# Moving the magnitudes of twelve feed-forward weight panels into the time mix of a fused decoder block

### What does this kernel compute?

```python
x = x + time_and_channel_mix(layernorm(x))       # RWKV block
x = x + cross_attention(layernorm(x), ctx)       # 16 heads, 128 keys
x = x + ffn(layernorm(x))

# time mix: k, v, r from three 512x512 weights, a decaying scan over time, W_out
# channel mix:
k2 = square(relu(xk @ W_key2))                   # 512 -> 2048
x  = x + sigmoid(xr @ W_recept2) * (k2 @ W_value2)

# ffn: ternary weights, so each of w_gate, w_up, w_down (512 x 2048) needs one mean first
scale = 1.0 / clip(mean(abs(w)), 1e-05)
wq = clip(round(w * scale), -1.0, 1.0) / scale
```

### What was edited?

All twelve magnitudes are taken in the time mix: one in each of the chunks 0 to 2, three in chunk 3 and six in chunk 4. `stream` puts their panels ahead of REC. In the channel mix `AFTER_KEY` holds weights only. The sums over panels come after step 4 of the channel mix, the totals at the start of `cm_values(1)`, and the means after step 11. `weight_low(O0)` moves behind the residual sums and their statistics. The load of the context's key weights is issued ahead of the last two early panels.

```diff
-    MAGS_TM = 6
+    MAGS_TM = 3 * NI
...
-    AFTER_KEY = [[("m", 6)], [("w", VAL1)], [("w", KEY3)], [("w", VAL2)], [("m", 7)], [("w", VAL3)], [("m", 8)],
-                 [("m", 9)], [("m", 10)], [("m", 11)], [("w", Q0)], [("w", Q1), ("w", O0)]]
+    AFTER_KEY = [[], [("w", VAL1)], [("w", KEY3)], [("w", VAL2)], [], [("w", VAL3)], [], [], [], [], [("w", Q0)],
+                 [("w", Q1), ("w", O0)]]
...
-            for i in range(6, early + 1):
+            for i in range(6, early - 1):
                 load_raw(i)
 
             sp.wait_ge(*panel_used[CK - RING])
             sp.dma_start(ctx_k[:, :, :], t["w_k"].rearrange("(k p) n -> p k n", p=P)).then_inc(ck_in, 16)
+            for i in range(early - 1, early + 1):
+                load_raw(i)
...
                 if not own:
                     weight_high(next(weights))
-                if c and not own:
+                if c:
                     magnitudes(next(mags))
                 if then < CHUNKS:
                     tm_normalise(then)
                 if c:
                     tm_exponentials(c, 2)
                 tm_receptance(c, 2)
+                if own:
+                    magnitudes(next(mags))
                 tm_highs(nxt, 0)
                 tm_exponentials(c, 3)
+                if own:
+                    magnitudes(next(mags))
                 tm_highs(nxt, 1)
                 tm_receptance(c, 3)
...
             tm_receptance(c, 3)
+            magnitudes(next(mags))
             tm_y_high(c - 1, 1)
+            magnitudes(next(mags))
             tm_y_high(c, 0)
+            magnitudes(next(mags))
             tm_y_high(c, 1)
+            assert next(mags, None) is None
             weight_high(REC)
...
+                if m == KT:
+                    for n in range(3):
+                        dve.wait_ge(mag_done, NI * (n + 1))
+                        v.tensor_reduce(sums[:, n, 4:5], sums[:, n, 0:4], AX_X, ALU.add).then_inc(sums_done, 1)
+                if m == 3 * KT - 1:
+                    mlink = Chain(dve, mean_link)
+                    dve.wait_ge(total_done, 3)
+                    mlink.mark(v.tensor_scalar(mean[:, :, 0], pMean[:, 0:3], 1.0 / (D * INNER), FLOOR, ALU.mult, ALU.max))
+                    mlink.settle()
+                    mlink.mark(v.tensor_scalar(mean[:, :, 2], mean[:, :, 0], 1.0 / 127.0, None, ALU.mult))
+                    v.reciprocal(mean[:, :, 1], mean[:, :, 0]).then_inc(mean_done, 1)
+
             weight_low(Q1)
 
-            dve.wait_ge(total_done, 3)
...
-            weight_low(O0)
...
                         ln_statistics(0, range(a, b), xa_stat)
+            weight_low(O0)
+
             def quantise_up(i):
...
-                    if n == 3 and tt == 2:
+                    if n == 1 and tt == 0:
                         pe.wait_ge(consts_done, 1)
```

More of the change, by code:

```diff
@@ L1317, in _ @@
                     kv_low(0)
[L1319 to L1323, removed]
-            weight_low(Q1)
-            dve.wait_ge(total_done, 3)
[L1327 to L1330, removed]
-            weight_low(O0)
+                if m == KT:
[9 more added lines that the diff above has]
+                    v.reciprocal(mean[:, :, 1], mean[:, :, 0]).then_inc(mean_done, 1)
+            weight_low(Q1)
             def ln_statistics(which, tiles, chain):
```

### What does the profiler show before the change?

How to read it: one execution, slowest core, us unless ns; L and a number is a source line. 1 busy time by engine, 2 the same in 40 slices (tenths; PEclk the granted TensorE clock), 3 DMA queues, 4 the chain that set the end, 5 groups by cost and what they waited for, 6 DMA issues and landing times.

```text
span 474.9 us, 5426 instructions; the slowest of 8 cores (466.7 to 474.9 us)
## 1 busy us (share of the span) xinstructions
PE 394.5 (83%) x1904; PEld 307.4 (65%) x1910; DVE 356.6 (75%) x560; ACT 258.0 (54%) x491; POOL 132.0 (28%) x152
## 2 busy tenths in 40 slices
PE   0589589499696978878999999986996869999996
PEld 0458468388695957756788778745875758854542
DVE  3788899799999999599357643576778894558673
ACT  1969645657384513755534444326229796447652
POOL 2050209021011435680000000008139572352110
PEclk9999789979898989789899999995999799999999
DMA  7772008022052270234055568640553332400001
GB/s 169 261 190 68 1 3 235 1 72 106 1 179 88 53 259 1 78 121 142 36 172 182 175 224 265 200 155 2 177 189 117 138 90 88 179 0 0 23 23 45
DMA packets 26730, 53.51 MB, mean 113 GB/s; under 512 B 1232, under 2 KB 1616, under 8 KB 26704
## 3 DMA queue, kind: packets, MB, share of 16 engines
q1 hardware_dynamic: 26704, 53.18, 34.9%
HBM read 52.12 MB, written 1.05 MB: 112 GB/s over the span
## 4 chain that ended last, share of the span: by engine, by line
DVE 33%; PE 23%; ACT 14%; DMA 14%; issue 9%; POOL 5%; SPq 1%; POOLq 0%; DVEq 0%; ACTq 0%
DVE tm_ab L1154 5%; DMA raw<-in_w_down 4%; PE ps L1842 3%; PE ps L1895 3%; DMA raw<-in_w_value 3%; DVE w_lo L1094 3%; DVE tm_x_lo L1111 3%; DMA raw<-in_w_gate 3%; DMA raw<-in_w_key 2%; PE ps L1785 2%; PE ps L1883 2%; ACT xa_E L964 2%; PE ps L1579 2%; DVE raw L1361 2%; DVE tm_ekv L1146 2%
## 5 line engine op out<-in xcount | busy, mean ns | idle before, releaser
L1579 PE MATMUL ps<-tm_x_hi,w_hi 128*128 128x512 f32 (+2 forms) x192 | 68.8, 373 | 26.5 <-DVE tm_ekv L1146 13.5
L1580 PE MATMUL ps<-tm_x_hi,w_lo 128*128 128x512 f32 (+2 forms) x192 | 66.9, 363 | 0.0
L1579 PEld LDWEIGHTS ps<-tm_x_hi,w_hi 128*128 128x128 f32 x192 | 39.5, 206 | 35.5 <-DVE tm_ekv L1146 14.8
L1094 DVE TENSOR_TENSOR w_lo<-raw,w_hi 128x2048 fp32r<-128x2048 f32 x17 | 40.0, 2353 | 23.3 <-ACT w_hi L725 23.3
L1584 PE MATMUL ps<-tm_x_lo,w_hi 128*128 128x512 f32 (+2 forms) x192 | 45.3, 357 | 1.2 <-DVE tm_x_lo L1111 1.1
L725 ACT ACTIVATE w_hi<-raw 128x2048 fp32r<-128x2048 f32 x17 | 32.5, 1915 | 24.3 <-DMA raw<-in_w_value 13.2
L1580 PEld LDWEIGHTS ps<-tm_x_hi,w_lo 128*128 128x128 f32 x192 | 39.7, 207 | 4.3
L1584 PEld LDWEIGHTS ps<-tm_x_lo,w_hi 128*128 128x128 f32 x192 | 34.0, 204 | 7.5 <-DVE tm_x_lo L1111 2.3
L806 ACT ACTIVATE raw<-raw 128x2048 f32<-128x2048 f32 x12 | 23.0, 1914 | 19.3 <-DMA raw<-in_w_down 14.6
L649 POOL TENSOR_TENSOR ln_sc<-ln_mv,eps 128x1 f32<-128x1 f32 (+1 forms) x6 | 2.1, 350 | 111.4 <-DVE ln_mv L1340 111.4
L1713 PE MATMUL ps<-cm_x_hi,w_hi 128*128 128x512 f32 x64 | 26.8, 419 | 4.2 <-DVE cm_rl L1286 3.9
(11 more groups left out here) (232 smaller groups left out, 1078.5 us busy)
## 6 DMA issues: line engine op xcount, KB each, us to landing
raw<-in_w_gate SPq DMA_DIRECT2D x8, 1024.0 KB, 6.4
raw<-in_w_up SPq DMA_DIRECT2D x8, 1024.0 KB, 5.2
raw<-in_w_down SPq DMA_DIRECT2D x8, 1024.0 KB, 7.1
raw<-in_w_key SPq DMA_DIRECT2D x5, 1024.0 KB, 7.6
raw<-in_w_value SPq DMA_DIRECT2D x5, 1024.0 KB, 7.8
tm_xi<-in_x SPq DMA_DIRECT2D x2, 1024.0 KB, 13.4
raw<-in_w_recept SPq DMA_DIRECT2D x2, 1024.0 KB, 7.8
raw<-in_w_q SPq DMA_DIRECT2D x2, 1024.0 KB, 5.6
```

Of the source, the lines that this page charges most:

```text
L1094: v.tensor_tensor(w_lo[n % RING][:, :, :], raw[i % RAW][:, :, :], w_hi[n % RING][:, :, :].bitcast(F32), ALU.subtract).then_inc(lo_done, 1)
L1579: mm(out[:, 0:N[c]], w_hi[i][:, k, cols], xh[k], start=k == 0, stop=False)
L1580: mm(out[:, 0:N[c]], w_lo[i][:, k, cols], xh[k], start=False, stop=False)
```

### How long did it take before?

| what | us |
|---|---|
| time, median of 2 runs (476.67 to 481.06) | 478.87 |
| the profiled execution's own time | 476.98 |
| its span (slowest core, core 2) | 474.9 |
| PE busy, share of the span | 394.5, 83% |
| DVE busy | 356.6, 75% |
| ACT busy | 258.0, 54% |
| ACT L806, one magnitude pass, mean of 12 | 1.914 |
| raw<-in_w_gate, 1 MB, median from issue to landing | 6.4 |

### What happened to the run time?

The kernel now needs 1.3% more time.

The kernel after took 480.97 us (median of 11 runs, 478.46 to 484.51), beside 475.4 us for the kernel before (10 runs). The ratio is 1.0128, with a 95% interval of 1.0096 to 1.016: about 6 us slower.

The account below looks back on a forecast made before the run. VectorE was taken to pace the time mix's own chunks, TensorE the channel mix's end. Terms +2.7 +0.3 -3.3 = -0.3 us, perhaps 1 us more gained, gave 477.5 us, no change, range 470 to 485.

Parts of the forecast that it names:

- a loss of 3.0 us in the time mix: Time mix, own chunks: 2.7 us from late roundings of chunk 4, plus 0.3 us for a later gate panel.
- a gain of 3.3 at the end of the channel mix: End of the channel mix: low parts of the normalised x start near 324.0 in place of 327.3 us.
- perhaps 1 us beyond: Perhaps 1 us more gained from earlier O1 and feed-forward loads.
- Both places: The time mix's two own chunks, where VectorE sets the pace, and the channel mix's end, where TensorE does.
- gain of the residual sums: End of the channel mix: sums follow TensorE tile by tile, third ready near 309.7 not 317.4, 7.7 us; 3.3 kept.
- The chain that the prediction named: After O0's low part, near 316: feed-forward load 5.5 us, raise and clamp 2.5 us, low parts of x near 324.0.
- The premise that the new order was needed: End of the channel mix: residual sums no longer wait behind O0's low part, which ended at 313.1 us.
- The magnitudes in chunk 3: Time mix: three magnitudes among ScalarE's roundings of chunk 4 delay the last third about 6.3 us; VectorE passes on 2.7.
- strongest way to slower: Chunk 3's third magnitude waits for a load issuable only after the first; later rows shift 7 us, about 489 us.
- a later gate panel: Time mix: 0.3 us added to the loss for a later panel of the gate.

### Why was the prediction wrong?

The forecast was no change, 477.5 us against 478.87: a loss of 3.0 us in the time mix, a gain of 3.3 at the end of the channel mix, and perhaps 1 us beyond. The kernel became 1.3% slower (480.97 against 475.4 us). Both places were the right ones; both terms were mis-sized, and in the same direction. On the mean of eight cores the time mix lost 4.8 us, 0.8 us was kept at the end of the channel mix, and nothing came beyond (from the low parts of the normalised x to the end 147.3 us, before 146.9). The time lies in the range given, 470 to 485 us, but the sum behind the forecast is 4.3 us short at the low parts of x.

**The main cause.** The change puts the low part of weight panel O0 behind the residual sums of the channel mix. That part frees the raw buffer of the first feed-forward panel, so this load is issued at 321.80 us, though the queue's issue before it was done at 301.90. VectorE then idles 5.89 us, and the low parts of the normalised x, for which TensorE's queries wait, stand behind the rounding of that panel. TensorE is idle for 6.0 us there on the mean of the eight cores (0.9 before), and its granted clock over the next 5 us is 0.56 (0.86 before). With O0's low part alone put back ahead of the residual sums, the idle time is 1.2 us and the clock 0.89. Cores with a granted clock above 0.91 then took 467.0 us on the mean, against 468.0 for the kernel before on the same chip; the kernel after, which ran on another occasion, has 474.8. On a chip with a lower clock the same edit, added to two others, won 5.1 to 6.4 us between cores of like clock. The other part of the slowdown is 4.8 us in the time mix; the gain of the residual sums, 5.4 us, would have paid for it.

**The gain of the residual sums: right in kind, wrong in what is kept.** The prediction said that the third tile would be ready 7.7 us sooner, and that the late load would leave 3.3 us. From the first relu to the statistics the kernel takes 100.0 us in place of 105.4 (means of eight cores), so the gain is 5.4 us. From the statistics to the low parts of x the kernel now takes 14.5 us in place of 9.9. So 0.8 us is kept, and not 3.3. The chain that the prediction named (O0's low part, load, raise, clamp, low parts of x) is the one in the trace, and its length was right: from the first relu to the low parts of x it comes to 114.8 us by the prediction's steps, and the kernel after takes 114.5. What failed is what this was set against. The prediction took its start from one core, core 2, the slowest before, which spent 118.1 us there (209.21 to 327.33), 108.2 of them up to the statistics; the mean of the eight cores is 115.3. So 2.8 of the 3.3 us were one core's longer way. The load was put at 5.5 us and took 5.83.

**The premise that the new order was needed.** The prediction took the wait of the residual sums behind O0's low part (it ended at 313.1 before) as something that the new order removes. With the magnitudes gone from the channel mix, ScalarE has O0's high part ready at 307.3 (310.8 before), VectorE is idle, and the low part costs the third tile nothing: from the first relu to the statistics the kernel takes 100.0 us with either order of these steps. The gain came from what the moved magnitudes left free, not from the swap.

**The magnitudes in chunk 3: 3.3 us, forecast 2.7.** Shown twice: with the three passes moved behind the roundings the low parts of chunk 4 end where they did before (19.6 us after the start of chunk 3, against 19.5), and with each pass cut to an eighth of its panel they end at 20.0. Most of it is ScalarE's own work, and moving it does not remove it: the first half of the output projection ends at 52.0 us before and at 55.4 after, at 54.2 with the passes moved and at 52.4 with the passes cut. The waits for three loads (1.49, 0.23 and 1.80 us on core 5) were not in the sum. Its strongest way to slower, the third pass waiting for a load that can only be issued after the first, is this wait of 1.80 us, where it allowed 7.

**The context's keys: missed.** The prediction allowed 0.3 us for a later gate panel and did not ask who waits for the other load that moved. The context's key weights, 1.5 MB, were issued at 165.26 us before and at 174.08 after, because the queue is served in order and must first issue the panels of the magnitudes. TensorE has the matmuls on them between the two halves of the output projection, and waited 2.47 us there, 1.4 on the mean of eight cores. That stretch takes 4.2 us in place of 2.4. With that load alone two panels earlier it takes 2.5, and the channel mix starts 1.5 us sooner. With the magnitudes of chunk 3 alone moved, it takes 6.1 us, and the channel mix starts at 85.7 in place of 86.3 us: of the 3.2 us won at the low parts of chunk 4, 1.2 are left at the end of the first half of the output projection, and the longer hole takes 1.9 more. So of the time mix's loss in the kernel after, 3.4 us have come by the end of the first half of the output projection, and the hole behind it adds 1.8; 4.8 are left at the start of the channel mix. Neither repair alone returns more than 1.5 us at the start of the channel mix.

The Trainium skill, "DMA: Bandwidth & Descriptors", section "Specifications", puts the limit of HBM at about 358 GB/s for one core. These traces do not show it as what ran out. In the kernel with the magnitudes of chunk 3 moved, core 1 drew 353 GB/s from 181 to 184 us, with the load of the context's keys on its way:

```profile
170.00:181.00 11.00, 8.38 (x34) 5.89 (x33) 10.89 (x12) 4.95 (x8) 4.81 (x6) 1.00 0.84 256
181.00:184.00 3.00, 0.11 (x1) 0.14 (x2) 3.00 (x4) 2.57 (x4) 2.38 (x4) 1.00 1.04 353
184.00:189.00 5.00, 5.00 (x28) 4.81 (x29) 3.36 (x8) 2.33 (x2) 2.85 (x7) 0.66 0.99 329
```

But core 0 of the kernel after drew 415 GB/s over 3 us, with the same load on its way:

```profile
172.00:175.00 3.00, 3.00 (x9) 2.33 (x8) 2.90 (x6) 0.36 (x2) 0.68 (x1) 0.53 1.06 415
```

(The columns are stretch, its length, busy time of PE, PEld, DVE, ACT and POOL, the granted clock, DMA share and GB/s.) In both stretches the core's 16 DMA engines were busy throughout (1.04 and 1.06).

**What stays open.** With the two repairs of the time mix together the channel mix still did not start at its old 81.5 us: it was at 85.7 and 86.6 on a chip with a lower clock. About 2.2 us of that showed at the old clock too, with the passes alone moved (54.2 against 52.0 us above), and only 0.4 with the passes cut, so ScalarE's steps for chunk 4 behind the moved passes are the likely cause of that part. How much of the rest is the lower clock is not shown, as no trace of the kernel before at that clock was taken. No run moved the six passes of chunk 4 away from the roundings of y, among which they stand, or took away their loads alone.

### What carries over to other kernels?

When a step is moved behind others in an engine's fixed order, ask first what buffer its end frees and who loads into it: here a 2.3 us step at the wrong place held up a load of 5.8 us and with it the next stage. Before swapping steps to shorten a wait, look whether the rest of the change has already removed it. Take the size of a term from the mean of several cores, not from the slowest one, whose way may be longer than usual. And compare spans between cores of like granted clock: here a plain difference of 10.2 us between the means of two kernels became 5.1 to 6.4.

### What did the runs show of the hardware?

- The loads were slow where they bunched. The 1.5 MB of the context's keys took 11.1 to 12.4 us from issue to landing on the eight cores before, 9.5 to 12.2 after, and 8.8 to 14.2 over all traced cores. The 1 MB panel at 321.80, alone in the queue, took 5.83 us.
- A short hole on TensorE cost more than its length. With the magnitudes of chunk 3 moved, on the core with the 3.25 us of idle time, the granted clock was 0.66 on the mean of the next 5 us (a mix of its levels of 1.2 and 2.4 GHz), and the 24 small matmuls took 4.23 us where they took 2.84 behind no hole. The Trainium skill, "TensorE: Matmul & The Clock Gate", "Part 1: The HAM clock gate", says that an idle array falls back to half rate; these rows agree. The length of the hole alone did not decide it: in one execution of the kernel after, the 24 behind a hole of 2.47 us took 2.92 us on core 5, at a clock of 1.00, and behind one of 2.51 us on core 4 they took 4.54 us, at 0.66.
- A fully busy TensorE was granted different clocks, even on one die. From 240 to 260 us, busy 20 of 20 us, all eight cores of the kernel before have a granted clock of 1.00. On the chip of the kernel with both repairs of the time mix, cores 0, 1, 4 and 5 have 0.81 in that stretch, and cores 2, 3, 6 and 7 have 1.00.
